# Between attention and experts of a two-layer metaformer on 8 cores: tap bands and bias moved into the attention, rows stored by chunk, weights and rows asked behind the stores, two block ends without GpSimd's drain

## The chip, the cores and the metric

The kernel runs as one program on the 8 cores of a Trainium2 chip. The metric is the device time of the slowest core in microseconds (us). A core has five engines: TensorE (PE in the profile, PEld for its weight loads), VectorE (DVE), ScalarE (ACT), GpSimd (POOL) and SyncE (SP), which here only issues DMAs. "POOLq" and the like are an engine's instruction queue.

## The reference

Two images of 48 x 48 pixels with 256 channels pass two layers. Layer 0 is softmax attention with a 3 x 3 depthwise convolution of the values (the "taps"), a projection with bias, and a mixture of 8 experts of which each token takes 2:

```
qkv = einsum('oc,bchw->bohw', w_qkv, ln(x));  8 heads of 32
out = softmax(k q * SCALE) v + conv3x3(v, w_lepe) + b_lepe
x   = x + w_proj out + b_proj
t   = tokens of x;  n = layernorm(t)
two best experts e of softmax(layernorm(n-input) Wr + br), weights renormalised
t   = t + sum over the two of weight * (gelu((n*g_e + s_e) W1_e + b1_e) W2_e + b2_e)
```

Layer 1 has windowed linear attention and a dense mixture; the change doesn't touch it.

## The kernel before

Four cores share an image. In layer 0 each computes all of its image's N = 2304 tokens; in layer 1 it computes its quarter. Channels lie on partitions in two tiles of 128 (CT = 2); `x_cm` is the residual stream, `out_cm` the attention's output.

The program is a row of blocks. A block gives each engine its list of instructions, with semaphores written out by hand, and no engine enters the next block before all have ended this one (L113). At its start SP clears the semaphores of the block before last (L118). At its end each engine drains; on GpSimd that is the `POOLq DRAIN` of the profile.

**Attention** (`softmax_attention`, L592). The work is 18 units (2 groups of 4 heads, 9 blocks of 256 queries), each with 18 key tiles. TensorE makes scores, ScalarE the exponentials, TensorE the values, VectorE the row maxima. GpSimd adds pairs of probability tiles (L1016, six in each unit, slots 0 to 5), divides the unit before by its sums (L994, behind slot 4), makes the low halves of the expert weights (L1000, behind slot 5) and adds the tap products (L989). VectorE divides the last unit (L953), since nothing is left to hide it. Then `add_taps` (L970 to L975) adds the tap sums of a tile to `out_cm`, in 12 bands of 4 image rows (192 tokens): those of tile 0 in unit 9, those of tile 1 after the last division. It waits for all divisions of its tile.

**Norm and routing** (`norm_route`, L1491). The tokens pass in 9 chunks of 256. For each: TensorE projects (L1576), VectorE adds to `x_cm` (L1691), TensorE turns the chunk to tokens on partitions and multiplies by the router's weights (L1591, L1592), VectorE takes mean and variance (L1698 to L1713, `shift_back` in L1710), ScalarE takes roots and normalises into 32 bit (`n`, L1659) and into the high halves of `rows` (L1661), GpSimd writes the low halves (L1874, `low`). GpSimd first adds the bias to `x_cm` in 18 instructions (L1869, `bias`); VectorE's add waits for its chunk's. ScalarE normalises chunk c only when the low halves of chunk c - 2 are made, since `n32` has two buffers.

Chunks 0 to 5 are batch 0, chunks 6 to 8 batch 1. For each batch VectorE picks the two best experts of each token (`choose`, L1723 to L1734), TensorE counts ranks (L1601, L1606), VectorE splits rank into unit and place (`split_place`, L1741 to L1747) and makes the two weights (`share_out`, L1754 to L1756; ScalarE has made an Exp, L1672). A sort by counting follows: `low_hot` (128 places, L1761, VectorE) and `col_hot` (144 columns, L1892 on GpSimd for batch 0, in three pieces of 8, one behind each of the next three low parts; L1769 on VectorE for batch 1) are 0/1 matrices whose product (L1615) puts every token's number, carried by `low_hot`, at its slot. `note` (L1881 to L1884) writes the 8 expert weights of each token behind its row.

Once batch 1 is ranked, VectorE works out which expert owns which tile (`tile_owners`, L1775 to L1800, ends in `w_row`), shares, places, `low_hot` and `col_hot` of batch 1, then `tile_columns` (L1806 to L1824) and `tile_rows` (L1831 to L1834, ends in `row_of`: the token rows of each tile).

SP stores `rows` to HBM as `x_tok`, one DMA per batch (L1565), when notes and low parts of that batch are there:

```python
for b, tiles in enumerate(tiles_of):
    sp.wait_ge(notes_ready, b + 1)
    sp.wait_ge(n_ready, last_of[b] + 1)
    sp.wait_ge(low_ready, last_of[b] + 1)
    sp.dma_start(x_tok[tiles.start * P:tiles.stop * P, :]..., rows[:, tiles]).then_inc(stored, 16)
```

GpSimd asks for the first expert's weight block by an indirect DMA when `w_row` is there (`ask_block`, L1921; 128 rows of 4364 numbers, 2.23 MB), makes the notes of batch 1, asks block 1, waits for `row_of` and both stores, and asks for the rows of the first three tiles (`ask_rows`, L1929, 5 halves of 128 tokens).

**Experts** (`sorted_experts`, L1938). 26 tiles: 17 wide ones of 256 slots and 9 narrow ones of 128, in a mixed order. GpSimd's queue first asks blocks 2 and 3 and the rows of tiles 3 and 4. For each tile TensorE turns the rows (L2009, `turn`), ScalarE takes x with the expert's gain and shift (L2062, L2063, needs the weight block), VectorE its low part (L2089), TensorE the hidden products (L153 to L155). The order of TensorE is turn(j+1), hidden(j), output(j-1). GpSimd scatters the results with an adding DMA (L1990) and asks further blocks and rows. Its last instruction is a wait for all scatters. **Sums** (`add_rows`, L2306): SP loads the sums (L2319), TensorE turns them, VectorE adds them; GpSimd and ScalarE have nothing to do.

## Time and profile before

| what | value |
|---|---|
| time, median of 3 runs | 1462.96 us (1462.23 to 1467.34) |
| the profiled execution, its own time | 1465.5 us |
| its span, core 5, the slowest of 8 | 1463.5 us (the others 1446.5 to 1460.9) |
| mean granted TensorE clock of the cores | 0.905 to 0.916 |
| busy in the span | PE 1217.0, DVE 888.7, ACT 835.2, POOL 847.2 us |
| attention of layer 0 | about 99 to 692 us |
| norm and routing of layer 0 | 692 to 781 us |
| experts of layer 0 | 781 to 1065 us |

All times of the sections below are of core 5, counted from the start of its span. The profile gives for each instruction its start and duration, and in brackets how long its engine had stood idle before it and what ended that idle time ("<-"). Instructions of one engine overlap by some 0.09 us, so that a train of them is a little shorter than the sum of their durations.

### The profile page before, as it was taken

What the parts mean: (1) busy time and instruction counts of PE and PEld (TensorE: products, weight loads), DVE (VectorE), ACT (ScalarE), POOL (GpSimd) and SP (SyncE); (2) the same over time, 40 slices, a digit from 0 to 9 for tenths busy, and PEclk for the clock granted to TensorE, in tenths of its full rate; (3) what the DMA queues carried; (4) which work ended last, traced back from release to release, by engine and by line L of the source; (5) the groups of instructions that cost most, each with busy time, mean ns of one, the idle gap of its engine ahead of it and who ended that gap; (6) DMA issues with size and microseconds to landing.
All of it is one profiled execution on the core that took longest, in us unless ns stands there. A gap on an engine that the chain in (4) does not pass through costs nothing. (4 is left out here: it accounts for less than half of the span.)

```text
span 1463.5 us, 48093 instructions; the slowest of 8 cores (1446.5 to 1463.5 us)
## 1 busy us (share of the span) xinstructions
PE 1217.0 (83%) x20945; PEld 958.7 (66%) x20945; DVE 888.7 (61%) x1766; ACT 835.2 (57%) x1410; POOL 847.2 (58%) x604
## 2 busy tenths in 40 slices
PE   5868999999999999996724989999667498698697
PEld 4542579867876776674624878888555287586566
DVE  3427878778887787861672554555346645366468
ACT  3321577777777788775514777777416435353134
POOL 3023369878878888896652555455223399930154
PEclk8885999999999999998866999999967799899779
DMA  4249222224222332220045799999352642621030
GB/s 122 87 147 227 53 70 73 70 76 123 73 74 70 100 103 73 70 64 35 9 160 182 222 271 264 275 244 274 87 136 74 185 101 56 141 61 32 1 102 31
DMA packets 90179, 168.90 MB, mean 115 GB/s; under 512 B 11816, under 2 KB 76080, under 8 KB 84336
## 3 DMA queue, kind: packets, MB, share of 16 engines
q1 hardware_dynamic: 77968, 96.28, 23.7%
q0 software_dynamic: 12000, 69.55, 16.7%
q8 instruction: 164, 2.69, 0.8%
q14 instruction: 47, 0.39, 0.1%
HBM read 124.71 MB, written 42.08 MB: 114 GB/s over the span
## 5 line engine op out<-in xcount | busy, mean ns | idle before, releaser
L933 DVE TENSOR_REDUCE part_max<-m_ps 128x1 f32<-128x512 f32 (+1 forms) x720 | 417.8, 632 | 123.0 <-PE m_ps L767 121.3
L906 ACT ACTIVATE prob<-s_ps 128x1024 f32<-128x1024 f32 x324 | 330.1, 1024 | 122.0 <-PE s_ps L786 120.3
L1016 POOL TENSOR_TENSOR prob<-prob 128x1024 f32<-128x1024 f32 x108 | 256.3, 2379 | 126.8 <-ACT prob L906 101.1
L767 PE MATMUL m_ps<-ks,qs 96*32 96x512 f16 (+1 forms) x2880 | 278.8, 374 | 16.7 <-DMA ks<-qk_scratch 13.0
L786 PE MATMUL s_ps<-qs,ks 128*32 128x256 f16 x5184 | 228.8, 275 | 17.8 <-ACT prob L906 10.2
L798 PE MATMUL acc_ps<-prob,vs 128*32 128x256 f32 x2592 | 226.4, 383 | 1.7 <-issue 1.3
L786 PEld LDWEIGHTS s_ps<-qs,ks 128*32 128x32 f16 x5184 | 173.9, 97 | 63.9 <-ACT prob L906 14.1
L767 PEld LDWEIGHTS m_ps<-ks,qs 96*32 96x32 f16 x2880 | 109.0, 97 | 55.9 <-DVE part_max L933 25.5
L1990 POOL DMA_INDIRECT acc_scratch<-y,row_of x43 | 70.2, 1631 | 126.3 <-DVE parts L2098 74.1
L798 PEld LDWEIGHTS acc_ps<-prob,vs 128*32 128x32 f32 x2592 | 105.2, 110 | 44.7 <-ACT taken_sb L851 6.4
L2122 DVE TENSOR_TENSOR hl<-h,hh 128x256 f16<-128x256 f32 (+1 forms) x208 | 78.8, 379 | 79.8 <-ACT hh L2080 79.8
L1276 ACT ACTIVATE kept<-s_ps 128x768 f32<-128x768 f32 x90 | 72.9, 811 | 94.1 <-PE s_ps L1205 94.1
L1306 DVE TENSOR_SCALAR kept<-s_ps 128x768 f32<-128x768 f32 x90 | 86.0, 956 | 65.2 <-PE s_ps L1205 65.2
L153 PE MATMUL h_ps<-x,w 128*128 128x256 f16 (+1 forms) x416 | 102.7, 261 | 23.0 <-DVE x L2089 20.7
L2074 ACT ACTIVATE h<-h_ps,w 128x256 f32<-128x256 f32 (+1 forms) x208 | 88.2, 424 | 57.3 <-PE h_ps L155 56.6
L1205 PE MATMUL s_ps<-qs,ks 124*32 124x192 f16 x2880 | 107.8, 251 | 12.6 <-issue 8.5
L1220 PE MATMUL acc_ps<-kept,vs 128*32 128x192 f32 x1440 | 107.3, 335 | 10.0 <-issue 9.2
L1205 PEld LDWEIGHTS s_ps<-qs,ks 124*32 124x32 f16 x2880 | 86.5, 98 | 26.0 <-issue 14.3
L154 PE MATMUL h_ps<-x,w 128*128 128x256 f16 (+1 forms) x416 | 102.3, 260 | 0.0
L155 PE MATMUL h_ps<-x,w 128*128 128x256 f16 (+1 forms) x416 | 102.3, 260 | 0.0
L2034 PE MATMUL y_ps<-w,hh 128*128 128x256 f16 x344 | 93.8, 273 | 0.0
L2036 PE MATMUL y_ps<-w,hl 128*128 128x256 f16 x344 | 93.8, 273 | 0.0
(322 smaller groups left out, 2601.3 us busy)
## 6 DMA issues: line engine op xcount, KB each, us to landing
raw<-in_L_ffn_W SPq DMA_DIRECT2D x16, 1024.0 KB, 9.5
w_scratch<-parts SPq DMA_DIRECT2D x16, 1024.0 KB, 5.4
ks<-in_penalties SPq DMA_DIRECT2D x12, 504.0 KB
ks<-qk_scratch SPq DMA_DIRECT2D x9, 576.0 KB, 10.0
v_scratch<-v_tok SPq DMA_DIRECT2D x12, 384.0 KB, 3.0
w_in<-in_L_ffn_w SPq DMA_DIRECT2D x16, 256.0 KB, 3.1
qs<-qk_scratch SPq DMA_DIRECT2D x54, 64.0 KB, 7.0
ks<-qk_scratch SPq DMA_DIRECT2D x24, 144.0 KB, 4.8
```

The source lines that it names most:

```text
L153: pe.matmul(out, w_hi, x_hi, start=first, stop=False)
L154: pe.matmul(out, w_hi, x_lo, start=False, stop=False)
L155: return pe.matmul(out, w_lo, x_hi, start=False, stop=last)
L767: mm = pe.matmul(m_ps[quarter * HD:(quarter + 1) * HD, n % BANKS, 0:size], qs[unit % Q_RING][0:3 * HD, h, first:first + HD], ks[unit // Q_ ...
L786: mm = pe.matmul(s_ps[i % 2][quarter * HD:(quarter + 1) * HD, h], ks[unit // Q_UNITS][:, h, first:first + HD], qs[unit % Q_RING][:, h], st ...
L798: mm = pe.matmul(acc_ps[h * HD:(h + 1) * HD, 0:QB], vs[unit // Q_UNITS][:, kt, h * HD:(h + 1) * HD], prob[:, i % PROBS, h], start=kt == 0, ...
L906: act.activation(prob[:, i % PROBS], s_ps[i % 2][:], ACT.Exp, scale=SCALE).then_inc(weighed, 1)
L933: dve.tensor_reduce(part_max[:, b, h * Q_TILES + tile, run:run + 1], m_ps[:, n % BANKS, 0:KEY_RUNS[run][1]], AX.X, ALU.max).then_inc(item_ ...
L1016: pool.tensor_tensor(prob2[:, pair % 2], prob[:, i % PROBS], prob[:, (i + 1) % PROBS], ALU.add).then_inc(paired, 1)
L1205: mm = pe.matmul(out.rearrange("p (b t) -> p b t", b=OWN_ROWS // BAND), ks[p % 2][:, h, key:key + CELL], queries_of(qs[g][:, h], block), s ...
L1220: mm = pe.matmul(acc_ps[h * HD:(h + 1) * HD, p % 2, 0:QUERIES], vs[g][:, row * CELLS + col, h * HD:(h + 1) * HD], kept[:, n % KEPT, h], st ...
L2034: pe.matmul(out, hh[:, b, m, tok], w2(j % W_RING, 0, m), start=m == 0, stop=False)
```

## The change

- In the attention, `add_taps` of tile 1 is split: ten bands when the divisions up to the last but one unit are done, two behind the last division. The bias adds move here, one of 256 tokens behind slot 5 of each unit on GpSimd; `norm_route` has none, and VectorE's add no longer waits for them.
- `rows` is stored by chunk (256 columns, without the weights), the 8 expert weights by batch in DMAs of their own, all on SP.
- On GpSimd the notes of batch 0 and two thirds of its `col_hot` come behind the low part of chunk 5, ahead of that of chunk 6; the last third behind the notes of batch 1, after the low part of chunk 8. The token numbers move from `low_hot` to `col_hot`, which so has two operations; `low_hot` is made in two tensor_tensor per batch.
- ScalarE loads the table of Exp ahead of the last batch by a small activation. VectorE does `share_out` of batch 1 ahead of `tile_owners`.
- GpSimd asks only weight block 0 in `norm_route`, behind all stores. The rows of the first three tiles and blocks 1 to 3 are asked at the start of the experts' block, rows first.
- The blocks of `norm_route` and `sorted_experts` are made with `no_gpsimd_drain=True`.

```diff
     def block(self, gathers=False):
-        with self.nc.Block() as block:
+        with self.nc.Block(no_gpsimd_drain=gathers) as block:
...
# softmax_attention, GpSimd
-            def add_taps(tile, quarter):
+            def add_taps(tile, bands, units):
                 pool.wait_ge(tap_step, (tile + 1) * (TAP_CHUNKS - TAP_PARTS))
-                pool.wait_ge(divided, Q_UNITS * (tile + 1))
+                pool.wait_ge(divided, Q_UNITS * tile + units)
...
                 if slot == 5:
+                    x = x_cm[:, tile, unit_in * QB:(unit_in + 1) * QB]
+                    pool.tensor_scalar(x, x, b_proj[:, tile:tile + 1], None, ALU.add).then_inc(biased, 1)
                     for n in (made + 2, made + 3):
...
-            for quarter in range(4):
-                add_taps(CT - 1, quarter)
+            full = (Q_UNITS - 1) * QB // BAND_TOKENS
+            add_taps(CT - 1, range(full), Q_UNITS - 1)
+            add_taps(CT - 1, range(full, BANDS), Q_UNITS)
# norm_route, SP
+            def store_notes(b):
+                tiles = tiles_of[b]
                 sp.wait_ge(notes_ready, b + 1)
+                sp.dma_start(x_tok[tiles.start * P:tiles.stop * P, COMB_AT:X_ROW]..., rows[:, tiles, COMB_AT:X_ROW]).then_inc(stored, 16)
+            for c in range(NCH):
+                sp.wait_ge(n_ready, c + 1)
+                sp.wait_ge(low_ready, c + 1)
+                sp.dma_start(x_tok[c * CH:(c + 1) * CH, 0:C]..., rows[:, c * PAIR:(c + 1) * PAIR, 0:C]).then_inc(stored, 16)
+                for b in range(LAST):
+                    if last_of[b] == c - 1:
+                        store_notes(b)
+            store_notes(LAST)
# norm_route, ScalarE, ahead of the wait for the last odds
+                        if b == LAST:
+                            act.wait_ge(sqrt_loaded, 1)
+                            act.activation(sqrt_set[:], eps5[:, 0:1], ACT.Exp).then_inc(sqrt_loaded, 1)
# norm_route, VectorE
-                dve.wait_ge(biased, CT * (c + 1))
...
+                for s in range(2):
+                    done = dve.tensor_tensor(low_hot[:, s, tiles], counting[:, 0:P].unsqueeze(1).broadcast_to(size),
+                                             low32[:, s, tiles].unsqueeze(2).broadcast_to(size), ALU.is_equal)
...
+            share_out(LAST)
             tile_owners()
-            share_out(LAST)
             split_place(LAST)
# norm_route, GpSimd
-            bias(0)
             pool.memset(spare[:], 0.0).then_inc(spare_set, 1)
-            for c in range(1, NCH):
-                bias(c)
             for c in range(NCH):
                 low(c)
                 for b in range(LAST):
-                    if last_of[b] == c - 1:
+                    if last_of[b] == c:
                         note(b)
-                    if last_of[b] < c and c - last_of[b] <= EARLY_PIECES:
-                        make_cols(b, c - last_of[b] - 1)
+                        make_cols(b, range(2))
+                    if c == NCH - 1:
+                        note(LAST)
+                        make_cols(b, range(2, EARLY_PIECES))
             pool.wait_ge(w_row_ready, 1)
+            pool.wait_ge(stored, 16 * (NCH + len(BATCHES)))
             ask_block(pool, w, w_in, w_dram, w_row, 0)
-            note(LAST)
-            for j in range(1, W_AHEAD):
-                ask_block(pool, w, w_in, w_dram, w_row, j)
-            pool.wait_ge(row_ready, 1)
...
-            for j in range(ROW_AHEAD):
-                ask_rows(pool, x_rows, rows_in, x_tok, row_of, j)
# sorted_experts, GpSimd
-            for j in range(W_AHEAD, W_RING):
+            for j in range(ROW_AHEAD):
+                ask_rows(pool, x_rows, rows_in, x_tok, row_of, j)
+            for j in range(1, W_RING):
                 ask_block(pool, w, w_in, w_dram, w_row, j)
```

## Rows read from the trace of the kernel before

**Rows 1.** Windows: stretch, length, busy us (instructions) by engine, PEclk, DMA share, GB/s.

```profile
691.00:772.00 81.00, 41.60 (x255) 35.79 (x255) 53.11 (x221) 27.32 (x62) 47.09 (x62) 0.73 0.26 89
```

**Rows 2.** Timeline of GpSimd in the attention: start, us, engine, line, instruction, count, [idle before].

```profile
454.53 2.39 POOL L1016 TENSOR_TENSOR prob<-prob 128x1024 f32<-128x1024 f32 x1 [0.70 <-ACT prob L906]
...
684.98 6.58 POOL L975 TENSOR_TENSOR out_cm<-out_cm,tap_sum 128x192 f32<-128x192 f32 x12 [8.96 <-DVE out_cm L953]
```

**Rows 3.** Timeline of GpSimd in norm and routing: first bias, first low parts, `col_hot`.

```profile
691.95 1.88 POOL L1869 TENSOR_SCALAR x_cm<-x_cm,b_proj 128x256 f32<-128x256 f32 x2 [0.38 <-POOLq L113]
...
708.67 2.26 POOL L1874 TENSOR_TENSOR rows<-n,rows 128x512 f16<-128x512 f32 x2
...
731.00 5.25 POOL L1892 TENSOR_SCALAR col_hot<-counting,col 128x144 f16<-128x144 f16 x8
```

**Rows 4.** Timeline of ScalarE: chunk 2 normalised, chunk 8 normalised, the table load behind it.

```profile
709.91 0.56 ACT L1659 ACTIVATE n<-t_ps,shift_back,rstd 128x256 f32<-128x256 f32 x1 [2.66 <-POOL rows L1874]
...
741.12 0.56 ACT L1659 ACTIVATE n<-t_ps,shift_back,rstd 128x256 f32<-128x256 f32 x1 [0.92 <-DVE shift_back L1710]
...
743.07 1.28 ACT L1672 ACT_TABLE_LOAD   x1
```

**Rows 5.** Timeline of VectorE: `shift_back` of chunks 0, 2, 3, 5, then the sort.

```profile
701.87 0.16 DVE L1710 SCALAR_TENSOR_TENSOR shift_back<-mean_var,rstd 128x2 f32<-128x2 f32 x1
...
707.50 0.16 DVE L1710 SCALAR_TENSOR_TENSOR shift_back<-mean_var,rstd 128x2 f32<-128x2 f32 x1
...
712.46 0.64 DVE L1710 SCALAR_TENSOR_TENSOR shift_back<-mean_var,rstd 128x2 f32<-128x2 f32 x1
...
718.89 0.64 DVE L1710 SCALAR_TENSOR_TENSOR shift_back<-mean_var,rstd 128x2 f32<-128x2 f32 x1
...
728.89 0.86 DVE L1756 TENSOR_TENSOR odds<-odds,shares 128x12 f32<-128x12 f32 x1
729.68 5.75 DVE L1761 TENSOR_SCALAR low_hot<-counting,low,sort_numbers 128x128 f16<-128x128 f16 x24
...
745.92 0.17 DVE L1775 COPY counts<-rank_ps 128x8 f32<-128x8 f32 x1 [0.97 <-PE rank_ps L1606]
...
751.53 0.18 DVE L1800 CAST w_row<-row 128x26 int32<-128x26 f32 x1
...
756.64 2.09 DVE L1769 TENSOR_SCALAR col_hot<-counting,col 128x144 f16<-128x144 f16 x12
...
763.94 0.19 DVE L1834 CAST row_of<-unit 128x52 int32<-128x52 f32 x1
```

**Rows 6.** Two source lines of layer norm: durations in ns, min/median/max.

```profile
L327 POOL TENSOR_TENSOR both<-x_cm x14: 790/992/1308, 14.8 to 1371.1; 128x384 f32<-128x384 f32 x12, 128x288 f32<-128x288 f32 x2
...
L277 DVE TENSOR_TENSOR wqk<-stage,wqk x2: 1220/1220/1220, 41.1 to 42.8; 128x1024 f16<-128x1024 f32 x2
```

**Rows 7.** The block end L113 between 1054 and 1070 us: GpSimd's drains, durations in ns.

```profile
L113 POOLq DRAIN  x2: 46/3070/6095, 1058.6 to 1064.9; - x2
```

**Rows 8.** Groups of lines, 691 to 781 us: busy us, mean ns, idle before, releasers.

```profile
L1929 POOL DMA_INDIRECT x_rows<-x_tok,row_of x5 | 4.7, 949 | 18.2 <-DMA x_tok<-rows 17.1 <-issue 1.1
```

**Rows 9.** Landings: stores L1565; weight block 2 (L1921); rows L1929, 700 to 800 us.

```profile
DMA to landing us min/median/max: 6.3/11.9/17.5
...
DMA to landing us min/median/max: 11.3/11.3/11.3
...
DMA to landing us min/median/max: 2.7/2.8/14.8
```

**Rows 10.** Timelines at the experts' start: turn(0), hidden products, x of tile 1, turn(3).

```profile
781.14 1.44 PE L2009 MATMUL x_ps<-ident,x_rows 128*128 128x128 f16 x12 [18.05 <-PEq L113]
784.93 0.39 PE L153 MATMUL h_ps<-x,w 128*128 128x256 f16 x1 [2.36 <-DVE x L2089]
...
793.58 0.44 ACT L2062 ACTIVATE x<-x_ps,w 128x128 f32<-128x128 f32 x1
...
804.87 0.61 PE L2009 MATMUL x_ps<-ident,x_rows 128*128 128x128 f16 x8
```

More of the change, by code:

```diff
@@ L969, in _ @@
         def _(pool):
-            def add_taps(tile, quarter):
+            def add_taps(tile, bands, units):
                 pool.wait_ge(tap_step, (tile + 1) * (TAP_CHUNKS - TAP_PARTS))
-                pool.wait_ge(divided, Q_UNITS * (tile + 1))
-                for band in range(quarter * BANDS // 4, (quarter + 1) * BANDS // 4):
+                pool.wait_ge(divided, Q_UNITS * tile + units)
+                for band in bands:
                     part = by_cell(out_cm[:, tile * N:(tile + 1) * N], band)
@@ L1023, in _ @@
                 if unit == Q_UNITS and slot == 5:
-                    for quarter in range(4):
-                        add_taps(0, quarter)
+                    add_taps(0, range(BANDS), Q_UNITS)
                 if slot == 5 and 1 <= unit <= PREPARED:
@@ L1032, in _ @@
                             add_product(tile, n)
-            for quarter in range(4):
-                add_taps(CT - 1, quarter)
+            full = (Q_UNITS - 1) * QB // BAND_TOKENS
+            add_taps(CT - 1, range(full), Q_UNITS - 1)
+            add_taps(CT - 1, range(full, BANDS), Q_UNITS)
 TILE_ROWS, TILE_TOP = 16, -8
@@ L1758, in make_lows @@
             def make_lows(b, ready):
-                for t in range(tiles_of[b].start, tiles_of[b].stop):
-                    for s in range(2):
-                        done = dve.tensor_scalar(low_hot[:, s, t], counting[:, 0:P], low32[:, s, t:t + 1], token_at[:, t:t + 1],
-                                                 ALU.is_equal, ALU.mult)
+                tiles = tiles_of[b]
+                size = [P, tiles.stop - tiles.start, P]
+                dve.wait_ge(placed, b + 1)
+                for s in range(2):
+                    done = dve.tensor_tensor(low_hot[:, s, tiles], counting[:, 0:P].unsqueeze(1).broadcast_to(size),
+                                             low32[:, s, tiles].unsqueeze(2).broadcast_to(size), ALU.is_equal)
                 done.then_inc(ready, 1)
@@ L1865, in _ @@
         def _(pool):
-            def bias(c):
-                for m in range(CT):
-                    x = x_cm[:, m, c * CH:(c + 1) * CH]
-                    pool.tensor_scalar(x, x, b_proj[:, m:m + 1], None, ALU.add).then_inc(biased, 1)
             def low(c):
@@ L1884, in note, with make_cols @@
                 pool.tensor_tensor(rows[:, tiles, COMB_AT:X_ROW], part[:, tiles], other[:, tiles], ALU.add).then_inc(notes_ready, 1)
[L1886 removed]
+            def make_cols(b, pieces):
                 pool.wait_ge(placed, b + 1)
                 first, size = tiles_of[b].start, tiles_of[b].stop - tiles_of[b].start
[L1890 to L1895 removed]
+                for piece in pieces:
+                    for t in range(first + piece * size // EARLY_PIECES, first + (piece + 1) * size // EARLY_PIECES):
+                        for s in range(2):
+                            done = pool.tensor_scalar(col_hot[:, s, t], counting[:, 0:COLS], col32[:, s, t:t + 1], token_at[:, t:t + 1],
+                                                      ALU.is_equal, ALU.mult)
+                    done.then_inc(cols_early, 1)
             pool.memset(spare[:], 0.0).then_inc(spare_set, 1)
[L1897 to L1898 removed]
             for c in range(NCH):
```

46 lines of the change are left out of this document (19 added, 27 removed).

## The prediction

> **What bounds the kernel now.** I read the windows of the stretch from the norm stage's start to the first asks for rows, then the timelines of its engines, then landings and drains. In those 81 us no engine is full: VectorE, the busiest, has 53 us, the DMA rings a quarter [rows 1]. So the stretch is a chain of waits, and a term counts only if it lies on the chain. Its links:
>
> (1) After the last division GpSimd adds twelve tap bands, 6.58 us, and nothing else runs [rows 2]. (2) Nine chunks pass projection and norm. By the starts of `shift_back` the step is 2.8 us early, 3.2 later, and 4.96 at chunk 3: ScalarE had lost 2.66 us at chunk 2, because GpSimd's first low parts stand behind eighteen bias adds [rows 3 to 5]. (3) VectorE finishes the first batch's shares at 728.89 + 0.86 = 729.75 (T below) and writes the `row_of` table at 764.13, T + 34.4 [rows 5]. (4) The last store of rows lands 17.5 us after its issue, since it shares the rings with two weight blocks; GpSimd is idle 17.1 us before it can ask for rows [rows 8, 9]. (5) Five asks and a drain; the first expert matmul is at 781.14, the first hidden product at 784.93 [rows 8, 10]. (6) At the end of the experts GpSimd's drain takes 6.095 us with all scatters landed, and everybody waits for it [rows 7].
>
> **The change, part by part.** The sum is made against the profiled execution: span 1463.5 us, its own time 1465.5, which is 2.5 above the median of the runs, 1462.96.
>
> *Taps by band.* Ten of the twelve bands need only divisions made before the last unit. GpSimd stood idle 8.96 us ahead of them [rows 2]; ten bands at 6.58/12 = 0.55 fit there, together with the last bias (0.94), so two remain behind the last division. Term: **-5.5**.
>
> *Bias in the attention.* 18 instructions at 1.88/2 = 0.94 [rows 3] join GpSimd's queue in the attention, one behind the sixth pair of each unit. Behind them stand two tap products or the next unit's first pair, which waits for ScalarE anyway: 0.70 us of idle in one of the tightest units [rows 2]. Cost 0, covered by that idle; if it were not there, 18 x 0.94 = 16.9 on the attention.
> In the norm stage chunk 2 no longer waits. But GpSimd's low parts (1.13 each) then run from the first chunk, and beside one `shift_back`, with two inputs in SBUF, ends after 0.64 instead of 0.16 [rows 3, 5]. So the steps are 3.1 and four times 3.2. Chunk 5's ends 16.0 us after chunk 0's, where it was 719.53 - 702.03 = 17.5: **-1.5**. Bounds: five steps of 2.8 (-3.4), and nothing gained. At T, the last division of shares took 0.86 beside a low part that now comes later; its plain time is 0.17: **-0.7**.
>
> *T to the table.* VectorE makes `low_hot` of batch 0 in two tensor_tensor of 1,536 elements. From 1.22 us for 1,024 [rows 6] that is 1.7 each, 3.4 against 5.75 [rows 5]. GpSimd's new order is notes (three tensor_tensor, 1.25, from T to 731.00), sixteen `col_hot`, and only then the low parts of chunk 6, for which ScalarE waits before it normalises chunk 8. Two prices are open.
> First, do the notes wait for `low_hot`? Rows show a two-input instruction held by the other engine's: 0.64 for 0.16 on VectorE [rows 5], up to 1.308 for a median of 0.992 on GpSimd [rows 6]. I take the full 3.4; the other end is 0. Beside GpSimd's bias, which reads one tensor, the same VectorE instruction took 0.16 [rows 3, 5].
> The Trainium skill (SBUF — State Buffer, "SBUF: two separate sides") has the shared port pair locked for a whole instruction, against any GpSimd instruction that reads SBUF. This trace agrees for two inputs and not for one. By the rule the sum is 1442; with no lock at all it is 1439.
> Second, `col_hot` gets a second operation. The nearest row is the same instruction with one, 5.25/8 = 0.66 [rows 3], which I take; the other end is twice that, +10.5 on sixteen. (VectorE pays 0.24 for 128 elements with two, 0.17 for 144 with one [rows 5].)
> So on GpSimd T + 3.4 + 1.25 + 10.5 + 1.13 = T + 16.3; then on ScalarE normalise chunk 8, 1.95, table load 1.28, two small activations 0.4 [rows 4]: T + 19.9. VectorE has chosen batch 1 at T + 3.4 + 9.5 = T + 13 (9.5 us lay between the end of `low_hot` and the choice's, where `counts` begins to wait [rows 5]) and now waits 7 us, because `share_out` is put ahead of `tile_owners`. From T + 19.9: shares 0.5; owners 5.8; placing 1.7; `low_hot` of six tiles as two instructions 1.8; twelve `col_hot` with two operations, 12 x 0.24 = 2.9; columns and rows 5.5 [rows 5]. `row_of` is ready at about T + 38.0 instead of T + 34.4: **+3.6**. GpSimd's last eight `col_hot` end near T + 27.5; TensorE enters them beside VectorE's late work and costs nothing, as before.
>
> *Stores by chunk.* Eleven stores on SP in place of two. The last chunk's (about T + 19.5) and the last notes' (near T + 22) meet empty rings; the bounds for a landing are 2.7 us, a gather of 128 rows, and 6.3, the 1,584 KB store [rows 9], so they are in by T + 28.3. Cover: `row_of` comes at T + 38. The first weight block is asked near T + 28 and lands within 11.3 [rows 9], T + 39.6, before ScalarE takes x at T + 43.5.
>
> *Block end.* From the table to the first expert matmul were 17.0 us. Now: 0.4 for the exit [rows 3], 0.95 + 0.27 to the second ask [rows 8], 2.8 to land [rows 9], 0.1 to start: 4.5. Term: **-12.5**. The wait for the store, three of the asks and the drain behind them go with it.
>
> *Weights behind rows.* Hidden products of tile 0 start at T + 38 + 4.5 + 3.8 = T + 46.3. Block 1 is asked at T + 38.4 + 5 x 1.22 = T + 44.5 and lands at T + 55.8; tile 1's x is wanted 8.65 after the hidden products' start [rows 10], T + 55.0: 0.8 late. The rows of tile 3 were asked behind two blocks and landed after 14.8 [rows 9], so 2 x 1.22 + 14.8 = 17.2 after the first block's issue; a third block adds some 6.6, about half of what is left of 17.2 when 4 of latency are taken off. They land at T + 68.3; TensorE wants them 19.9 after the hidden products' start [rows 9, 10], T + 67.0: 1.3 late. Term: **+2.1**.
>
> *Drain at the experts' end.* All DMAs have landed before it starts, and the following block gives GpSimd nothing to do, so what drain is left there is hidden behind its load and sums. **-6.1** [rows 7].
>
> **Sum**: -5.5 - 1.5 - 0.7 + 3.6 - 12.5 + 2.1 - 6.1 = -20.6 us. 1465.5 becomes 1444.9; the median 1462.96 becomes **1442.4**.
>
> **Rivals.**
> 1. GpSimd's long queue costs more: with two operations at 1.3 us 1442.4 + 10.5 = 1453; at VectorE's ratio (+0.21 x 16) 1446. For it: VectorE's rows. Against: 0.66 for 144 elements can't be mostly arithmetic where 1.13 buys 512 with two inputs. 0.14.
> 2. It is lighter: the notes are not held up (-3.4), nothing is late for tiles 1 and 3 (-2.1), the steps are 2.8 (-1.9): 1435. For it: `choose` ran beside `col_hot` with little loss. 0.14.
> 3. The change doesn't do what it says: a drain of 6.1 stays at the experts' end, under another name or in another wait: 1448.5. 0.05.
> 4. The bias costs in the attention. One unit's edge has 0.70 of idle for 0.94 of work; were it so with all, and nothing behind had slack, +16.9: 1459. Against: this pair's wait is for ScalarE. 0.03.
> 5. Slower than before: the last notes go out as 768 pieces of 32 bytes, and the first weight block stands behind their landing, with 11.3 of its own ahead of x. It costs nothing up to 10.2 us after T + 22 and one for one from there; at 17.5, the slowest landing of such a store [rows 9], 1450; slower than before only from 30.8 on, so at 40 us 1442.4 + 29.8 = 1472. Against: 1,536 pieces of 1,056 bytes landed in 6.3. 0.02. The Trainium skill (DMA: Bandwidth & Descriptors, "Specifications") has pieces under 512 bytes written by read-modify-write, which speaks for this rival; no row here shows their price.
>
> **How the numbers follow.** The forecast holds 0.62, the rivals 0.14, 0.14, 0.05, 0.03, 0.02. The range reaches from rival 2 to the upper end of rival 1, 1435 to 1453. A measurement of this kernel tells some 0.5%, 7.3 us, from no change. Under 1455.6 lie the forecast and rivals 1 to 3, 0.95, less 0.03 for dear terms that stack up: faster 0.92. Rival 4 and those stacks: same 0.06. Slower 0.02.
>
> **What the profile after would show.** Ten tap bands before the last division, two behind, the norm stage 5.5 us earlier. Steps of 3.2 without one of 5. `low_hot` at 1.7 each with the first note behind them; `col_hot` at 0.66; a gap of 7 us on VectorE between `odds` and `shares` of batch 1. `row_of` 38 us after the first shares, the first expert matmul 4.5 after that. Short waits at tile 1's x and tile 3's turn. No 6.1 us between the last scatter and the load of the sums. It is wrong if VectorE doesn't wait there, if the last store lands after `row_of`, or if the attention is longer.

## The result, and the profile after

The changed kernel takes 1448.2 us (median of 4 runs, 1443.5 to 1452.7), against 1464.4 beside it (1462.2 to 1467.3): a ratio of 0.9897, 95% interval 0.9866 to 0.9928, or some 15 us. The forecast was 20.6 less. The profiled execution took 1449.9 us, its slowest core being core 1 with a span of 1448.1; the eight spans run from 1423.5 to 1448.1 (before: 1446.5 to 1463.5). So the changed kernel is faster by about 1%; that much is clear of the interval. The cores differ by up to 13 us in the attention alone, so the slowest core is a noisy witness, and the argument goes by stages: means over the eight cores, each end read off one instruction of the timelines. The tail and the way to `row_of` repeat within 0.3 us wherever their code is the same. Over the thirteen profiles with the changed order the chunks' stage lies between 35.4 and 36.4 (mean 35.9), and the experts take 274.0 to 278.9 in twelve of them (mean 275.5); both terms are looser than one profile makes them look.

| stage (us, mean of 8 cores) | before | after | moved | forecast |
|---|---|---|---|---|
| attention, from first to last exp of scores | 539.0 | 536.4 | -2.6, noise | 0 |
| start of the last exp to first projection ("tail") | 14.2 | 8.7 | -5.5 | -5.5 |
| first projection to the start of `odds` of batch 0 | 36.7 | 35.4 | -1.3 | -1.5 |
| start of `odds` to start of the write of `w_row` | 22.6 | 27.9 | } +5.5 | } -0.7 + 3.6 |
| `w_row` to `row_of` | 12.5 | 12.8 | } | } |
| `row_of` to the first expert matmul | 17.0 | 5.7 | -11.3 | -12.5 |
| experts, to the issue of the last scatter | 272.6 | 274.8 | +2.2 | +2.1 |
| last scatter to the load of the sums | 10.9 | 5.7 | -5.2 | -6.1 |

Without the attention the moved terms sum to -15.6; the ratio gives -15.1, with an interval of -10.5 to -19.6. Below, "shares to `row_of`" is the sum of rows four and five: 35.2 before, 40.7 after. (It begins at the start of `odds`, so it holds that instruction too, the 0.7 of the forecast's term.)

The tap bands, timeline of GpSimd on core 1, against [rows 2] (start, us, engine, line, what, and the idle time before it):

```profile
676.88 0.92 POOL L1030 TENSOR_SCALAR x_cm<-x_cm,b_proj 128x256 f32<-128x256 f32 x1
677.76 5.57 POOL L975 TENSOR_TENSOR out_cm<-out_cm,tap_sum 128x192 f32<-128x192 f32 x10
685.87 1.13 POOL L975 TENSOR_TENSOR out_cm<-out_cm,tap_sum 128x192 f32<-128x192 f32 x2 [2.54 <-DVE out_cm L953]
```

Ten bands lie ahead of the last division and two behind, and there are still 2.5 us of idle between.

From T on, the same engine, against [rows 3]:

```profile
723.36 1.80 POOL L1891 TENSOR_TENSOR part<-hot,shares 128x96 f32<-128x96 f32 x1 [6.42 <-DVE odds L1768]
725.12 1.86 POOL L1892 TENSOR_TENSOR other<-hot,odds 128x96 f32<-128x96 f32 x1
727.06 0.39 POOL L1894 TENSOR_TENSOR rows<-part,other 128x96 f32<-128x96 f32 x1
727.43 13.27 POOL L1903 TENSOR_SCALAR col_hot<-counting,col,sort_numbers 128x144 f16<-128x144 f16 x16
740.68 2.25 POOL L1884 TENSOR_TENSOR rows<-n,rows 128x512 f16<-128x512 f32 x2
...
747.09 8.32 POOL L1903 TENSOR_SCALAR col_hot<-counting,col,sort_numbers 128x144 f16<-128x144 f16 x8
755.59 1.22 POOL L1925 DMA_INDIRECT w<-w_scratch,w_row  x1 [0.19 <-issue]
765.08 0.97 POOL L1933 DMA_INDIRECT x_rows<-x_tok,row_of  x1 [8.27 <-POOLq L113]
```

VectorE and ScalarE beside it, against [rows 4, 5]:

```profile
723.11 0.17 DVE L1768 TENSOR_TENSOR odds<-odds,shares 128x12 f32<-128x12 f32 x1
723.20 3.57 DVE L1775 TENSOR_TENSOR low_hot<-counting,low 128x1536 f16<-128x1536 f16 x2
...
735.58 0.16 DVE L1746 TENSOR_TENSOR odds<-top 128x6 f32<-128x6 f32 x1
745.51 0.17 DVE L1766 TENSOR_SCALAR shares<-odds 128x6 f32<-128x6 f32 x1 [9.77 <-ACT odds L1685]
...
763.12 0.21 DVE L1846 SCALAR_TENSOR_TENSOR unit<-rank_ps,sort_numbers 128x52 f32<-128x52 f32 x1 [1.54 <-PE rank_ps L1652]
```

```profile
741.92 0.57 ACT L1669 ACTIVATE n<-t_ps,shift_back,rstd 128x256 f32<-128x256 f32 x1 [10.34 <-POOL rows L1884]
...
745.28 0.19 ACT L1685 ACTIVATE odds<-odds 128x6 f32<-128x6 f32 x1
```

Read it as one chain: the two notes are held until the two `low_hot` are through (the notes take 1.80 and 1.86 here, and 0.35 each in the kernel before); sixteen `col_hot` take 0.83 each; ScalarE stands 10.3 us for the low part behind them; VectorE stands 9.8 for ScalarE. T is 723.28 and `row_of` is written at 764.04, T + 40.8. At the end VectorE waits 1.5 us for TensorE's lookup, since TensorE's table could start only when the last eight `col_hot` were there. They took 8.32 us, but not 1.04 each: six took 0.84 to 0.86 and one 0.96, and the last took 2.40. It began 0.10 us after the first of the two `low_hot` of batch 1, and it ended 0.7 after the second:

```profile
752.90 1.83 DVE L1775 TENSOR_TENSOR low_hot<-counting,low 128x768 f16<-128x768 f16 x2
...
753.00 2.40 POOL L1903 TENSOR_SCALAR col_hot<-counting,col,sort_numbers 128x144 f16<-128x144 f16 x1
```

This is so on seven of the eight cores. On core 3 the last `col_hot` began 0.09 us before `low_hot`; none of its 24 took over 0.96, the first `low_hot` took 1.17 for 0.95, the wait for the lookup was 0.41, and shares to `row_of` took 39.9 in place of 40.5 to 41.2:

```profile
L1903 POOL TENSOR_SCALAR col_hot<-counting,col,sort_numbers x24: 835/838/957, 717.9 to 743.5; 128x144 f16<-128x144 f16 x24
```

TensorE's table and lookup on core 1:

```profile
755.46 6.37 PE L1625 MATMUL table_ps<-low_hot,col_hot 128*72 128x128 f16 x72 [18.79 <-POOL col_hot L1903]
762.39 0.62 PE L1652 MATMUL rank_ps<-select,table 72*128 72x52 f32 x4 [0.56 <-ACT table L1687]
769.14 1.03 PE L2015 MATMUL x_ps<-ident,x_rows 128*128 128x128 f16 x8 [6.13 <-DMA x_rows<-x_tok,row_of]
```

The stores, from issue to landing, first those of the notes and then the nine of the chunks, against 17.5 us for the slowest of [rows 9]:

```profile
DMA to landing us min/median/max: 2.0/2.5/3.1
...
DMA to landing us min/median/max: 2.2/2.2/3.2
```

Where the 11.3 us of the block end went can be read from both traces. The end of `row_of` to the first ask took 7.9 on the mean before and 1.0 after: -6.9, the wait for the store. The first ask to the first expert matmul took 8.9 before and 4.5 after: -4.4, the asks and the drain. In the kernel before, the drain ended 2.1 to 3.7 us after the last of the five asks had ended (mean 2.7); on core 5, where the last ask ended at 778.73 and the drain at 780.86:

```profile
777.78 0.95 POOL L1929 DMA_INDIRECT x_rows<-x_tok,row_of  x1 [0.27 <-issue]
...
L113 POOLq DRAIN  x1: 6343/6343/6343, 774.5 to 774.5; - x1
```

The experts' start has two faces. On core 1 (below, first two lines) ScalarE's second and third gelu come late. The brackets name TensorE's products, whose rows had ended long before (the second's at 775.67). What came late is the semaphore that TensorE raises with each product: it rose for the second at 778.93, and for the third to the sixth at 781.16, 781.23, 781.31 and 781.38. On core 6 it rose as usual, 1.28 apart at first, and the forecast's two late arrivals are seen instead.

```profile
778.95 0.48 ACT L2080 ACTIVATE h<-h_ps,w 128x256 f32<-128x256 f32 x1 [3.47 <-PE h_ps L155]
...
781.18 0.48 ACT L2080 ACTIVATE h<-h_ps,w 128x256 f32<-128x256 f32 x1 [1.30 <-PE h_ps L155]
```

```profile
779.04 0.46 ACT L2068 ACTIVATE x<-x_ps,w 128x128 f32<-128x128 f32 x1 [0.92 <-DMA w<-w_scratch,w_row]
792.83 0.34 PE L2015 MATMUL x_ps<-ident,x_rows 128*128 128x128 f16 x3 [0.91 <-DMA x_rows<-x_tok,row_of]
```

### The profile page after: what moved, and what is told of

Its sections match the earlier page's. It is cut to its first block and busy times, and to the rows that moved or that the text cites. A ratio compares the mean times of both kernels' runs of the same rounds, so it can differ in the third digit from the quotient of the medians.

```text
span 1448.1 us, 48070 instructions; the slowest of 8 cores (1423.5 to 1448.1 us)
## 1 busy us (share of the span) xinstructions
PE 1213.2 (84%) x20945; PEld 953.8 (66%) x20945; DVE 885.5 (61%) x1734; ACT 836.9 (58%) x1411; POOL 856.4 (59%) x604
## 5 line engine op out<-in xcount | busy, mean ns | idle before, releaser
L767 PE MATMUL m_ps<-ks,qs 96*32 96x512 f16 (+1 forms) x2880 | 284.5, 374 | 15.5 <-DMA ks<-qk_scratch 12.2
L786 PE MATMUL s_ps<-qs,ks 128*32 128x256 f16 x5184 | 233.8, 276 | 20.2 <-ACT prob L906 10.0
L798 PE MATMUL acc_ps<-prob,vs 128*32 128x256 f32 x2592 | 231.5, 384 | 1.4 <-issue 1.1
L786 PEld LDWEIGHTS s_ps<-qs,ks 128*32 128x32 f16 x5184 | 176.6, 97 | 67.3 <-ACT prob L906 14.2
L1222 PE MATMUL acc_ps<-kept,vs 128*32 128x192 f32 x1440 | 103.5, 333 | 11.6 <-issue 9.5
L1207 PE MATMUL s_ps<-qs,ks 124*32 124x192 f16 x2880 | 104.4, 249 | 10.5 <-issue 8.0
L1207 PEld LDWEIGHTS s_ps<-qs,ks 124*32 124x32 f16 x2880 | 83.1, 97 | 27.1 <-issue 17.4
```

What stands on the lines that cost most here:

```text
L767: mm = pe.matmul(m_ps[quarter * HD:(quarter + 1) * HD, n % BANKS, 0:size], qs[unit % Q_RING][0:3 * HD, h, first:first + HD], ks[unit // Q_ ...
L786: mm = pe.matmul(s_ps[i % 2][quarter * HD:(quarter + 1) * HD, h], ks[unit // Q_UNITS][:, h, first:first + HD], qs[unit % Q_RING][:, h], st ...
L798: mm = pe.matmul(acc_ps[h * HD:(h + 1) * HD, 0:QB], vs[unit // Q_UNITS][:, kt, h * HD:(h + 1) * HD], prob[:, i % PROBS, h], start=kt == 0, ...
L1207: mm = pe.matmul(out.rearrange("p (b t) -> p b t", b=OWN_ROWS // BAND), ks[p % 2][:, h, key:key + CELL], queries_of(qs[g][:, h], block), s ...
L1222: mm = pe.matmul(acc_ps[h * HD:(h + 1) * HD, p % 2, 0:QUERIES], vs[g][:, row * CELLS + col, h * HD:(h + 1) * HD], kept[:, n % KEPT, h], st ...
```

## The experiments

All start from the changed kernel unless said otherwise; one profile each, and the stage means of its eight cores. The three combined versions were also timed.

**What sets `row_of`.** Three kernels on the same chip.

*Low part ahead* (GpSimd's list):

```
-                    if last_of[b] == c:
+                    if last_of[b] == c - 1:
                         note(b)
                         make_cols(b, range(2))
```

> The low part of chunk 6 ahead of the first notes and sixteen col_hot on GpSimd; nothing else differs from the changed kernel. Two theories of why T to row_of took 40.7 us (mean of 8 cores) in place of the predicted 38.0. Theory A, VectorE's list: its 9.8 us wait for the Exp sets the end; then the wait goes, T to w_row falls from 27.9 to about 19, and T to row_of by as much, to about 32. Theory B, GpSimd's list and the table behind it: low part 1.1 + sixteen col_hot 13.3 + two low parts 2.3 + notes 1.5 + eight col_hot 8.3 end near T + 31, table products 6.4 and the lookup follow; T to w_row falls to about 19, but T to row_of only by 1 to 2 us, to about 39.

Measured: shares to `w_row` 21.3, shares to `row_of` 38.1 (-2.6). Theory A wanted 32. `w_row` came 6.6 us sooner, and most of that was given back at the table: on core 1 VectorE then waited 4.66 for the lookup. What was gained is that GpSimd's own list ended sooner, at T + 29.3 in place of T + 32.1, since it no longer waits for ScalarE and the shares ahead of its last eight.

*Owners first* (VectorE's list):

```
-            share_out(LAST)
             tile_owners()
+            share_out(LAST)
```

> Only VectorE's order: tile_owners ahead of the last share_out, as in the kernel before; GpSimd's order is that of the changed kernel. Theory A (VectorE's list sets the end): the owners' 5.3 us fall into the wait for the Exp, T to w_row is about 18 and T to row_of falls from 40.7 by 5 to about 35.5. Theory B (GpSimd's list and the table behind it): T to w_row is about 18 too, T to row_of stays within 1 us of 40.7, and VectorE's wait ahead of the table's rows grows from 1.5 us to about 6.

Measured: shares to `w_row` 20.6 (18 was expected; one of the owners' instructions took 2.92 us for 0.29 beside GpSimd's two low parts), and shares to `row_of` 40.8, unchanged from 40.7. The wait ahead of the table's rows grew from 1.54 to 5.62:

```profile
756.53 0.21 DVE L1846 SCALAR_TENSOR_TENSOR unit<-rank_ps,sort_numbers 128x52 f32<-128x52 f32 x1 [5.62 <-PE rank_ps L1652]
```

Theory B holds as to what comes last. VectorE's wait of 9.8 us, the most eye-catching row after the change, is not what the end hangs on; taking its work out of the way alone gives nothing.

*Both orders, and eight `col_hot` from GpSimd to VectorE* (`low(6)` ahead, `tile_owners` first, and behind it on VectorE):

```
+            for t in range(first + 2 * size // EARLY_PIECES, tiles_of[0].stop):
+                for s in range(2):
+                    done = dve.tensor_scalar(col_hot[:, s, t], counting[:, 0:COLS], col32[:, s, t:t + 1], token_at[:, t:t + 1],
+                                             ALU.is_equal, ALU.mult)
+            done.then_inc(cols_early, 1)
```

> Low part of chunk 6 ahead of notes and col_hot; tile_owners ahead of share_out; and the last eight col_hot of batch 0 made by VectorE behind tile_owners (8 x 0.24 = 1.9 us) in place of GpSimd's 8.3. Theory B (GpSimd's list and the table are what holds row_of): VectorE is then the bound, T to row_of about 33 in place of 40.7, the run 7 to 8 us under the changed kernel, about 1440.5 against 1448. Theory A would get no more from it than from the two orders alone (T to row_of 33 to 35). If both are wrong, because something else holds the table, T to row_of stays at 39 or more.

Measured: 35.4 (-5.3), where 33 was expected; ratio to before 0.9854 (0.9773 to 0.9936). The eight took 1.90 us on VectorE for GpSimd's 8.32:

```profile
730.72 1.90 DVE L1875 TENSOR_SCALAR col_hot<-counting,col,sort_numbers 128x144 f16<-128x144 f16 x8
```

Most of the missing 2 us are collisions: the owners took 7.1 us on the mean instead of 5.2, beside GpSimd's two low parts (on core 1 6.7, with 2.14 for 0.34 in one instruction).

**What the token numbers cost in `col_hot`.** Back into `low_hot`, with the form of before (24 and 12 tensor_scalar with two operations; `col_hot` with one), nothing else:

```
-                    done = dve.tensor_tensor(low_hot[:, s, tiles], counting[:, 0:P].unsqueeze(1).broadcast_to(size),
-                                             low32[:, s, tiles].unsqueeze(2).broadcast_to(size), ALU.is_equal)
+                        done = dve.tensor_scalar(low_hot[:, s, t], counting[:, 0:P], low32[:, s, t:t + 1], token_at[:, t:t + 1],
+                                                 ALU.is_equal, ALU.mult)
...
-                            done = pool.tensor_scalar(col_hot[:, s, t], counting[:, 0:COLS], col32[:, s, t:t + 1], token_at[:, t:t + 1],
-                                                      ALU.is_equal, ALU.mult)
+                            done = pool.tensor_scalar(col_hot[:, s, t], counting[:, 0:COLS], col32[:, s, t:t + 1], None, ALU.is_equal)
```

> The token numbers back in low_hot: 24 and 12 tensor_scalar with two operations on VectorE, col_hot with one operation on both engines; orders as in the changed kernel. Theory C: the second operation is the price, col_hot falls from 0.83 to 0.66 on GpSimd (a quarter) and sixteen take 10.6 in place of 13.3. Theory D: the 0.83 is the place, beside VectorE's chains, and one operation costs the same 0.8. The notes: a tensor_tensor of 1,536 held them; beside 24 short tensor_scalar they should take about 0.4 each and not 1.8. By C, T to row_of is about 40.7 + 0 - 2.7 - 1.4 = 36.5 to 37; by D it stays near 39 to 41.

Measured: 34.7 (-6.0), the whole loss of the stage and a little more, though VectorE spends 5.76 us on `low_hot` for 3.57. GpSimd on core 1, where T is 711.23:

```profile
711.31 0.35 POOL L1888 TENSOR_TENSOR part<-hot,shares 128x96 f32<-128x96 f32 x1 [6.42 <-DVE odds L1768]
...
712.48 10.19 POOL L1900 TENSOR_SCALAR col_hot<-counting,col 128x144 f16<-128x144 f16 x16
722.64 2.25 POOL L1881 TENSOR_TENSOR rows<-n,rows 128x512 f16<-128x512 f32 x2
...
730.09 5.05 POOL L1900 TENSOR_SCALAR col_hot<-counting,col 128x144 f16<-128x144 f16 x8
```

Theory C holds for the price: 0.64 each with one operation against 0.83. But its sum of 36.5 to 37 had left the last eight out, and the run takes two things back at once, the second operation and the tensor_tensor form of `low_hot`. The traces keep them apart. Sixteen `col_hot` gave back 3.1 us and the last eight 1.7, by the operation; the notes gave back 2.9 (0.35 against 1.80 for the first) and the last `col_hot` 1.6, by the form, since no long two-input `low_hot` holds them now. VectorE's choice of batch 1 came later by 4.5 (2.2 from `low_hot`, the rest in its own two-input instructions, up to 1.15 for 0.31 on this core, beside the low parts that now fall on them), but that list had 9.8 to spare.

**All of it.** Numbers in `low_hot`, low part ahead, all 24 `col_hot` in one go, owners first:

> The token numbers back in low_hot (one operation in col_hot), the low part of chunk 6 ahead of the first notes, all 24 col_hot of batch 0 in one go on GpSimd behind those notes, and tile_owners ahead of the last share_out. Theory C (col_hot's second operation and notes held by the long low_hot are what fill GpSimd's queue): from T, low part 1.2, notes 1.2, 24 x 0.64 = 15.3, so the table has its columns at T + 18 and TensorE enters batch 0 beside VectorE's work; ScalarE's chunk 8 waits for nothing; T to w_row 21 to 22, T to row_of about 33.5, 7 us under the changed kernel and 1 under the run with the numbers back in low_hot alone; the run about 1441. A rival (E): VectorE's two-input instructions of choose and tile_owners collide with GpSimd's low parts whatever the order, and T to row_of stays at 34.7 or above.

Measured: 35.1, with `w_row` at 22.6; ratio 0.9847 (0.9782 to 0.9912). Rival E: no better than the numbers alone. The low parts now meet the owners, where a product of 64 elements took 1.78 for 0.22:

```profile
729.00 1.78 DVE L1794 TENSOR_TENSOR earlier<-sort_numbers,wide 128x64 f32<-128x64 f32 x1
```

Then six of batch 1's twelve `col_hot` moved to GpSimd, which idles there:

```
-                for t in range(tiles_of[b].start, tiles_of[b].stop):
+                for t in range(tiles_of[b].start + 3, tiles_of[b].stop):
...
                         note(LAST)
+                        pool.wait_ge(placed, LAST + 1)
+                        for t in range(tiles_of[LAST].start, tiles_of[LAST].start + 3):
+                            for s in range(2):
+                                done = pool.tensor_scalar(col_hot[:, s, t], counting[:, 0:COLS], col32[:, s, t:t + 1], None, ALU.is_equal)
+                        done.then_inc(cols_early, 1)
```

> The run with the orders and the numbers back in low_hot, and six of the twelve col_hot of batch 1 moved to GpSimd, which idles there. Theory K (VectorE's list alone now sets row_of): six col_hot at 0.17 fewer on VectorE, T to row_of 34.1 in place of 35.1; GpSimd's six take 3.8 beside VectorE's low_hot (2.8) and six col_hot (1.0), so no wait. Theory E (collisions eat such gains): stays at 35. The run as a whole about 1440, 8 under the changed kernel.

Measured: 34.7 (-0.4 of the expected -1.0), ratio to before 0.9810 (0.9738 to 0.9882), the lowest of all; shares to the first expert matmul 40.8 against 46.4. It beats the kernel before. That it beats the changed kernel is shown by its stages and not by the total: the intervals of the two ratios overlap.

**The drains.** Restored one at a time, by `core.block()` for `core.block(gathers=True)`. First at the end of norm and routing:

> Only GpSimd's drain at the end of norm and routing is back. Theory F (a drain costs from where GpSimd's queue gets to it): it starts behind the first weight block's issue, at about T + 33.6, and with 2 to 6.3 us is over before row_of at T + 40.7; row_of to the first expert matmul stays 5.7, the 11.3 us won there are the asks' and the stores' alone. Theory G (it ends only when the weight block has landed, 11 us behind its issue, T + 44.5): row_of to the first expert matmul grows by about 4 to 9.5.

Measured: `row_of` to the first expert matmul 6.4 in place of 5.7. In size this is F's, in mechanism G's: the drain ended 9.5 to 10.4 us after the issue of the weight block on all eight cores. The landing itself is in the trace on two of them: on core 7 it comes 9.8 after the issue, at 756.7, with the drain's end at 756.8; on core 5 9.6 after it, with the drain's end 9.7 after it. (G's 4 to 9.5 rested on a landing of 11.3.) It outlasts `row_of` by 0.7 to 1.6 us and puts the first ask off by 1.1 on the mean. So where the new order has it, a drain would cost about 1 us; in the old order, behind five asks, it ended 2.7 after the last of them (above). This run doesn't tell the stores' share from the asks'; the two traces above do. Its line on core 1, ns:

```profile
L113 POOLq DRAIN  x1: 13949/13949/13949, 747.2 to 747.2; - x1
```

In this run the experts took 278.9, with 294.6 on core 1, and the whole run took 1467.5 us, no less than the kernel before; see below. Then at the end of the experts:

> Only GpSimd's drain at the end of the experts is back. If the drain was what the 5.2 us there were, the last scatter to the load of the sums is 10.9 again (+5.2) and everything ahead of it stays. If the time went with something else (the shorter stretch of scatters, SP's list), it stays at 5.7.

Measured: 11.8, +6.1. Here everything has landed, and the drain is there on each core with 6.6 us, as it is in the changed kernel, but one block later and hidden:

```profile
L113 POOLq DRAIN  x2: 40/3322/6604, 1041.3 to 1048.1; - x2
```

**Weights at the experts' start.** Second block asked ahead of the rows:

```
             ask_block(pool, w, w_in, w_dram, w_row, 0)
+            ask_block(pool, w, w_in, w_dram, w_row, 1)
...
-            for j in range(1, W_RING):
+            for j in range(2, W_RING):
```

> The second weight block is asked in norm and routing, right behind the first, and not behind the rows of tiles 0 to 2. The experts took 2.2 us more than before. Theory H (weights late): tile 1's x comes in time; of the 2.2 some 1 to 2 go. Theory I (ScalarE's irregular gaps of 2 to 5 us behind its first activations on cores 0 to 3, with three weight blocks in flight, are what costs): with one block less in flight behind the rows the gaps get fewer; the same 1 to 2 us go, but tile 0's activations are what shows it. Theory J (chance, or the gathers' total): the experts stay within 1 us of 274.8. The rows of tile 0 may land later behind two blocks: row_of to the first expert matmul up to 7 in place of 5.7.

Measured: `row_of` to the first expert matmul 9.2 (+3.5), experts 274.0 (-0.8): a loss of 2.7. No gap lies behind the first gelu on any core, but on three cores it now lies ahead of it: from the first expert matmul to the first gelu it takes 8.7, 6.9 and 9.2 us on cores 1, 2 and 3, where it takes 5.3 on the others. On core 3 TensorE's semaphore rose four times within 0.22 us at 778.73, though the first product's row had ended at 774.8:

```profile
778.75 0.47 ACT L2081 ACTIVATE h<-h_ps,w 128x256 f32<-128x256 f32 x1 [4.88 <-PE h_ps L155]
```

Cores 1 and 3 took 278 and 280. Tile 1's x waits for no block any more, as Theory H wanted, but within the spread of the experts' stage the 0.8 proves neither theory. Then the opposite, blocks 2 and 3 held back:

```
+            ask_block(pool, w, w_in, w_dram, w_row, 1)
+            for n in range(ROW_AHEAD, ROW_RING - 1):
+                ask_rows(pool, x_rows, rows_in, x_tok, row_of, n)
+            pool.wait_ge(h_split, MT - 2)
+            for j in range(2, W_RING):
                 ask_block(pool, w, w_in, w_dram, w_row, j)
```

> Changed kernel; weight blocks 2 and 3 are asked behind the rows of tiles 3 and 4, and only once VectorE has split the sixth hidden product of tile 0. Theory I (gathers of weights in flight stretch ScalarE's first activations on cores 0 to 3, 2.1 to 5.1 us where 1.3 is usual): the starts of the first three gelu activations are 1.3 or less apart on all cores and the experts take 272.5 to 273.5 in place of 274.8. Theory H' (blocks come late instead): a gap opens ahead of tile 2's or 3's x, and the experts take 275 to 278.

Measured: experts 273.0 (-1.8), the lowest of all runs with the changed order (274.0 to 278.9 in the other twelve). Two cores, 2 and 3, still had one gap each (3.1 and 3.0 between starts), where the changed kernel had four cores with 2.1 to 5.1. The gap of H' is there as well, on every core: tile 2's x waited 0.7 to 3.2 us for its block, 1.4 on core 6. But the stage did not get longer by it, where H' had 275 to 278.

```profile
784.21 0.56 ACT L2072 ACTIVATE x<-x_ps,w 128x256 f32<-128x256 f32 x1 [1.36 <-DMA w<-w_scratch,w_row]
```

**Taps and bias.** The bands whole again (`add_taps(CT - 1, range(BANDS), Q_UNITS)`):

> All twelve tap bands of the second tile behind the last division again; the bias stays in the attention. The term of the prediction: the tail is 14.2 again in place of 8.7 (+5.5), nothing else moves. A rival, that the bias's move and not the bands gave part of it: less than 5.5.

Measured: tail 14.2, +5.5 to the tenth. The other stages stayed, but for the experts with 276.9 (281.2 and 285.0 on cores 2 and 3).

Three instructions for each bias:

```
+                    for again in range(2):
+                        pool.tensor_scalar(x, x, 1.0, None, ALU.mult).then_inc(biased, 1)
+                        pool.wait_ge(biased, 3 * unit + again + 1)
                     pool.tensor_scalar(x, x, b_proj[:, tile:tile + 1], None, ALU.add).then_inc(biased, 1)
```

> Each of the 18 bias instructions in the attention comes with two more on the same tile (times 1.0), 36 x 0.94 = 34 us of work more on GpSimd's queue. If the queue has slack there (GpSimd was idle 86 us in all ahead of its pair sums, waiting for ScalarE), the attention stays at 536 to 540; if a bias lies bare where a unit ends, it grows by up to 34, and a third of the growth over two is what the one costs.

Measured: attention 541.6, above the 536 to 540 of a slack queue; tail 9.5. The attention of the other twelve runs with the bias in it lies between 534.2 and 540.1, mean 537. So 34 us more work on GpSimd cost some 5 us there, by one profile where the others spread over 6, and 0.8 in the tail. By proportion the 17 us that the change put there would cost 2.4, an estimate; the attention itself shows no such cost, 537 against 539.0 before. GpSimd's idle time ahead of its pair sums, first in the changed kernel and then here, took the rest:

```profile
L1016 POOL TENSOR_TENSOR prob<-prob 128x1024 f32<-128x1024 f32 x108 | 256.3, 2380 | 113.5 <-ACT prob L906 86.1 <-PE acc_ps L822 27.4
```

```profile
L1016 POOL TENSOR_TENSOR prob<-prob 128x1024 f32<-128x1024 f32 x108 | 256.1, 2378 | 75.6 <-ACT prob L906 52.4 <-PE acc_ps L822 23.1
```

## Why the prediction was right or wrong

The direction was right and the gain too large by 5 us of 20.6. The time lies inside the stated range because the range reached up to the first rival, half of which came true. The largest miss is one step, the way from T to the table. Term by term:

*Taps, -5.5*: measured -5.5, twice.

*Chunk steps -1.5, odds -0.7*: the ends of `shift_back` of chunks 0 and 5 stand 16.1 apart on core 1 (forecast 16.0), in steps of 2.8 to 3.2 without one of 5, and `odds` took 0.17 for 0.86. But core 5 was not typical: before, the same stretch took 17.5 us on four cores, 16.6 on one and 15.9 on three, so that on the mean of the eight only 0.7 was won there, half of the term. The stage as a whole gave 1.3 in this pair of profiles; its cores lie at two levels after, 34.7 to 35.0 and 36.6 to 37.2.

*T to the table, +3.6*: this is the step that failed, +6.2 on the mean (5.5, with the 0.7 of `odds` added back); on core 1 T + 40.8 where T + 38.0 was forecast. What was right in it: `low_hot` at 1.8 each (forecast 1.7), the notes held for its whole length, a VectorE wait between `odds` and `shares` (9.8 for the 7 forecast). Two costs were missing.

The first is the term that was mis-sized, `col_hot`'s second operation: taken at no cost (0.66), it made an instruction 0.83. On the first sixteen that is 2.7 us, and it drew VectorE's wait out: shares at T + 22.2 for T + 19.9. The text had that as half of its first rival, at VectorE's ratio (1446).

The second is the path of the last eight, which had been costed at nothing, "TensorE enters them beside VectorE's late work". They end at T + 32.1 where the forecast had T + 27.5: 1.6 for a later start, 1.4 for the second operation, 1.6 because the last one is held by batch 1's `low_hot`. The prediction had asked that question for the notes of batch 0 and not for this place, though it had made both `low_hot` long two-input instructions. With the table behind them the last eight are last by 1.5. That the whole is 2.8 late on core 1 and not 3.8 is because VectorE's list behind the shares was 1.1 shorter than forecast (the owners took 5.1 for 5.8, clear of GpSimd's low parts).

The kernel with the owners first shows that this second path sets the end alone once VectorE's wait goes. And the prediction took the move of the numbers as given: it saves 2.2 us of `low_hot` on VectorE, where at that point nothing is short, and costs 9.3 on GpSimd's queue, 4.8 by the second operation and 4.5 by what the new form of `low_hot` holds up. Of these 6.0 reach `row_of`.

The Trainium skill (SBUF — State Buffer, "SBUF: two separate sides") has the shared port pair held for the whole of a VectorE instruction with two inputs in SBUF, against any GpSimd instruction that reads SBUF. The held notes agree, 1.80 and 1.86 against 0.35 beside short single-input instructions, and so does the last `col_hot`, 2.40 against 0.84, though it reads one tensor and two scalars. The prediction's reading, that the trace agrees for two inputs and not for one, was drawn from one short VectorE instruction that a GpSimd bias did not hold; for the other direction it was wrong.

*Block end, -12.5*: measured -11.3. `row_of` to the first ask took 1.0 on every core where 0.4 was forecast, and on cores 4 and 5 the first matmul came 1.2 and 1.7 us later than on the others. The mechanism was right, and the two traces divide it: 6.9 for the store, 4.4 for the asks and the drain. Put back in the new order, the drain costs about 1.

*Stores by chunk, 0*: right, with room: they landed in 2.0 to 3.2, where up to 10.2 was free. The fifth rival is refuted. The fourth too: the attention was not longer.

*Weights behind rows, +2.1*: measured +2.2, by two causes and only one of them forecast, so that the near agreement is luck (over twelve profiles it is +2.9). On the die without gaps (cores 4 to 7) tile 1's x waits 0.9 for its block on core 6 alone and tile 3's rows are 0.3 to 1.2 late (forecast 0.8 and 1.3), and the experts take 1.1 more than before on the mean of the four. On cores 0 to 3 they take 3.3 more. There ScalarE's first activations are stretched by some 4 us in all, which hides both waits.

*Drain at the experts' end, -6.1*: the drain was 6.1; its return costs 6.1 (its row is 6.6 there). The stage gained 5.2 because the last scatter's completion and SP's clearing of semaphores, from the exit at 1050.0 to the load at 1051.2 on core 1, take 0.9 more on the mean than in the kernel before. A drain of 6.6 stays, one block later, and is hidden there, as the forecast had said; the third rival did not come true.

So -20.6 became -15.6 by +2.6 at the table, +1.2 at the block end, +0.9 at the last drain and a few tenths in the chunks and the weights.

What stays open is the gap at the experts' start. ScalarE waits there for TensorE's semaphore, which rises late and then several times in a row; why it does, no row shows. It hits the cores of one die: cores 4 to 7 in all four experiments that ran on one chip, cores 0 to 3 in all eight on another and in the profile of the changed kernel; the kernel before has it on one core only, 3.4 us between the first two gelu starts. With one weight block in flight less it hit three cores of four, ahead of the first gelu, and with two held back it was smaller. That speaks for the gathers' traffic and does not show it. The 294.6 us of core 1 in one run begin with a wait of 8.6 ahead of its first gelu, of the same kind, and the 285.0 in another with 7.8.

## What to carry to other kernels

Before an operand is moved from one engine's instruction to another's, price it on the queue that receives it and ask which of the two is short just there: here 2 us saved on an engine that was about to wait cost 9 on the queue it waited for, and 6 at the end. When many short instructions become two long ones, ask at every place where it runs what the other engine does just then: the same change of form held the notes in one place and the last `col_hot` in another. A long idle before an instruction is no proof that it sets the end; a second path may arrive just behind it. Reordering VectorE's list gained nothing, because GpSimd's list came last; reordering GpSimd's gained as much as that list got shorter, 2.6 us. And what a drain costs depends on what stands ahead of it: it took 6.1 to 6.6 with everything landed, and lasted to the landing where a gather was in flight. It is free only where the other engines have work beyond that.

## What the runs showed of the hardware

- GpSimd's tensor_scalar over 144 f16 elements took 0.64 us with one operation and 0.83 with two. VectorE does the same two operations in 0.24.
- One long two-input VectorE instruction holds a GpSimd one for its length: a tensor_tensor (1.80 us for 0.35), and a tensor_scalar with two scalars from memory (2.40 for 0.84, on seven of eight cores). Which starts first decides: on the eighth core the GpSimd one began 0.09 us ahead, took 0.84, and VectorE's took 1.17 for 0.95. One tensor_scalar list of VectorE (24 in 5.76 us) didn't hold the notes.
- The other way round a GpSimd low part of 1.15 us stretches VectorE's two-input instructions of 26 to 144 elements from 0.2 to 0.4 to as much as 1.25, and two low parts to as much as 2.92. Beside GpSimd's tensor_scalar instructions of 0.83, in the changed kernel, the same ones of 48 elements took 0.32 at most.
- A drain of GpSimd with a gather in flight ended with the gather's landing, 9.5 to 10.4 us after its issue (the landing itself was seen on two cores); with none in flight it took 6.1 in the kernel before and 6.6 after.
- A store of notes in pieces of 32 bytes landed in 2.0 to 3.1 us, no later than the chunks' 256 KB with 1,024 byte pieces, 2.2 to 3.2.
